# A four-layer graph network on one core: a sixth of the last layer's edge weighting on ScalarE, sorting steps in halves, and two reorderings in the second layer

**Trace summary.** How to read it: one execution, slowest core, us unless ns; L and a number is a source line. 1 busy time by engine, 2 the same in 40 slices (tenths; PEclk the granted TensorE clock), 3 DMA queues, 4 the chain that set the end, 5 groups by cost and what they waited for, 6 DMA issues and landing times.

```text
span 2877.2 us, 43225 instructions
## 1 busy us (share of the span) xinstructions
PE 1876.9 (65%) x15603; PEld 1374.0 (48%) x15603; DVE 2296.7 (80%) x4164; ACT 743.9 (26%) x1489; POOL 1259.4 (44%) x1073
## 2 busy tenths in 40 slices
PE   4753999998989733333333333333348599989995
PEld 2542555555456413233332332222324488889884
DVE  7888655142369879999999999999935999999997
ACT  3212444201047421111111111111114444444442
POOL 2002100330004037777777777777767000005996
PEclk8785999999999855555555555555569699999997
DMA  1001211233311025555555555555541000000001
GB/s 49 1 0 44 84 81 80 53 129 124 143 60 47 8 74 150 153 153 156 150 154 149 147 151 145 149 145 150 147 128 29 1 2 2 2 2 25 2 2 46
DMA packets 157136, 238.69 MB, mean 83 GB/s; under 512 B 68462, under 2 KB 85500, under 8 KB 154549
## 3 DMA queue, kind: packets, MB, share of 16 engines
q10 hardware_dynamic: 58176, 105.93, 11.5%
q0 software_dynamic: 32576, 59.60, 8.8%
q1 hardware_dynamic: 66229, 71.03, 7.4%
HBM read 152.80 MB, written 83.65 MB: 82 GB/s over the span
## 4 chain that ended last, share of the span: by engine, by line
PE 37%; POOL 30%; issue 13%; DVE 12%; DMA 6%; ACT 2%; POOLq 0%; SPq 0%; DVEq 0%; ACTq 0%
POOL shared L693 21%; POOL T L721 8%; PE bank L1018 7%; PE bank L891 7%; PE bank L1174 5%; PE bank L1167 5%; PE bank L894 3%; DVE sort_memory L1614 3%; DMA shared<-table,idx 3%; DVE sort_memory L1615 3%; PE bank L867 2%; DMA idx<-m_dram 2%; PE bank L1121 1%; PE bank L820 1%; PE bank L1148 1%
## 5 line engine op out<-in xcount | busy, mean ns | idle before, releaser
L693 POOL DMA_INDIRECT shared<-table,idx x808 | 813.7, 1007 | 380.1 <-issue 235.8
L974 PE MATMUL bank<-ident,shared 128*128 128x128 f32 x808 | 224.8, 434 | 675.5 <-DMA shared<-table,idx 675.5
L721 POOL DMA_INDIRECT T<-row_scan,last_row x50 | 261.8, 5237 | 652.6 <-DMA row_scan<-T 638.0
L974 PEld LDWEIGHTS bank<-ident,shared 128*128 128x128 f32 x808 | 144.3, 216 | 756.1 <-DMA shared<-table,idx 741.3
L1371 ACT ACTIVATE shared<-bank 128x512 f32<-128x512 f32 x202 | 120.7, 597 | 954.3 <-PE bank L982 947.1
L1174 PE MATMUL bank<-shared,R 128*128 128x216 f32 (+1 forms) x1500 | 343.8, 359 | 0.0
L1909 DVE TENSOR_TENSOR_SCAN shared<-shared,bank 128x512 f32<-128x512 f32 x202 | 258.5, 1280 | 84.9 <-PE bank L974 55.7
L2131 DVE TENSOR_TENSOR R<-R,doubled_memory 99x1368 bf16<-99x1368 bf16 x350 | 300.2, 858 | 0.0
L1167 PE MATMUL bank<-R 99*128 99x75 bf16 x6300 | 279.5, 200 | 25.4 <-issue 15.3
L1167 PEld LDWEIGHTS bank<-R 99*128 99x128 bf16 x6300 | 255.5, 99 | 75.3 <-issue 49.9
L1487 ACT ACTIVATE shared<-bank 128x450 f32<-128x450 f32 x350 | 196.0, 563 | 298.1 <-PE bank L1167 296.5
(11 more groups left out here) (376 smaller groups left out, 2994.9 us busy)
## 6 DMA issues: line engine op xcount, KB each, us to landing
shared<-restart_max ACTq DMA_DIRECT2D x202, 256.0 KB, 3.7
scan<-shared ACTq DMA_DIRECT2D x202, 256.0 KB, 3.3
shared<-count_dram SPq DMA_DIRECT2D x10, 2812.5 KB, 10.0
count_dram<-shared SPq DMA_DIRECT2D x7, 2812.5 KB, 10.0
shared<-table,idx POOLq DMA_INDIRECT x808, 3.3
idx<-m_dram SPq DMA_DIRECT2D x202, 2.0 KB
T<-keep_rows SPq DMA_DIRECT2D x2, 1575.0 KB, 6.6
row_scan<-T SPq DMA_DIRECT2D x12, 256.0 KB, 3.3
```

Source lines behind the costliest of these rows:

```text
L693: pool.indirect_dma_start(rows[:, s, j, :], None, table_dram, bass.IndirectOffsetOnAxis(ap=idx[s][:, j:j + 1], axis=0))\
L721: pool.indirect_dma_start(whole_rows[:, t, :], None, row_scan, bass.IndirectOffsetOnAxis(ap=last_row[:, t:t + 1], axis=0))\
L974: mm = pe.transpose(bank[s][:, j:512:4], rows[:, s, j, :], ident[:, :])
```

**Starting point.**

- median of three runs: 2881.03 us
- the profiled execution: 2879.04 us, span 2877.2 us
- busy: VectorE / TensorE / GpSimd / ScalarE: 80% / 65% / 44% / 26%
- weighting, L2131 (VectorE): 350 times, 858 ns mean
- builds, L1167 (TensorE): 6300 times; idle before them 25.4 us
- pack evictions, L1487 (ScalarE): 350 times, 563 ns mean
- gathers, L693 (GpSimd): 808 times, 1007 ns mean; idle before them 380.1 us, 235.8 of it issue

**Task.**

```python
def _L1_gnn_ref(x, edge_index, W, b, gamma, beta):
    row, col = ...            # the edges and a loop at each node
    h = x @ W.T + b
    deg = segment_sum(ones, row)
    norm = (deg ** -0.5)[row] * (deg ** -0.5)[col]
    agg = segment_sum(norm[:, None] * h[row], col)
    out = relu(agg)
    ...                       # layer norm with gamma and beta
    return out + x

def _L3_gnn_ref(x, edge_index, edge_weight, W):
    out = x @ W
    row, col, ew = ...        # the edges, and a loop of weight 1 at each node
    degree = segment_sum(ew, row) + 1.0
    d = where(isinf(degree ** -0.5), 0, degree ** -0.5)
    norm = d[row] * ew * d[col]
    return segment_sum(out[col] * norm[:, None], row)

x = layernorm(x + L0(x)); x = layernorm(x + L1(x))
x = layernorm(x + L2(x)); x = layernorm(x + L3(x))
```

**Change tried.** Four things. In the last layer VectorE weights five of the six chunks of a pack; ScalarE weights the sixth by three activations with a scale of one value per partition, a pack ahead of its evictions, and TensorE waits for both. The code matrix is laid out chunk by chunk for this. In the second layer the first five packs of a group are made before the long scan rather than behind it, and the scaling with relu of the sums moves from VectorE to ScalarE. In the sort with weights, the three 1024-wide VectorE instructions of a step across partitions become six 512-wide ones.

```diff
@@ ScalarE, second layer
+            for g in range(G):
+                act.wait_ge(v_taken, VJ["agg1", g] + 1)
+                for t in tiles(g):
+                    relu = act.activation(R3[:, t, :], R3[:, t, :], ACT.Relu, scale=nv[:, DIS, t:t + 1])
+                relu.then_inc(rectified, 1)
@@ ScalarE, last layer
+            def last_chunk_weighted(n):
+                q = n // WPACKS * WG + n % WPACKS // WP
+                low, code, found = wpacks[n % WRING]
+                act.wait_ge(wlow_ready[n % WRING], n // WRING + 1)
+                for k in range(3):
+                    weight = last_weights[n // WPACKS][0:CE, k, n % WPACKS:n % WPACKS + 1]
+                    last = act.activation(code[0:CE, PACK - 1, k, :], found[0:CE, PACK - 1, :], ACT.Copy, scale=weight)
+                last.then_inc(wlast_ready, 1)
...
             act.wait_ge(parts_ready, 2)
+            for kind in range(2):
+                act.activation(last_weights[kind][0:CE, :, :], weight_parts[kind][0:CE, :, PACK - 1:CHUNKS0:PACK], ACT.Copy)\
+                    .then_inc(last_weights_known, 1)
+            act.wait_ge(last_weights_known, 2)
+            last_chunk_weighted(0)
             for q in range(2 * WG):
                 if q + 1 < 2 * WG:
                     double_weighted(q + 1)
                 if q >= 2:
                     act.wait_ge(wsums_ready, q - 1)
                 for i, n in enumerate(packs_of(q)):
+                    if n + 1 < 2 * WPACKS:
+                        last_chunk_weighted(n + 1)
                     act.wait_ge(wbuilt, n + 1)
@@ TensorE, last layer, weighted_build(n)
                 pe.wait_ge(wcode_ready[n % WRING], n // WRING + 1)
+                pe.wait_ge(wlast_ready, n + 1)
@@ VectorE, sort, a step across partitions
-                    step(dve.scalar_tensor_tensor(keys[new][:, :], other_key, -1.0, keys[cur][:, :], ALU.mult, ALU.min))
+                    for half in (slice(0, SF // 2), slice(SF // 2, SF)):
+                        least = dve.scalar_tensor_tensor(keys[new][:, half], other_key[:, half], -1.0, keys[cur][:, half],
+                                                         ALU.mult, ALU.min)
+                    step(least)
...
@@ VectorE, second layer
             group_of_one_hots(1, packs1, RG, 0, skip=OH)
+            group_of_one_hots(0, packs1, RG + 1, 0, stop=OH)
             dve.wait_ge(keep_all_loaded, 16)
             dve.wait_ge(z_taken, 3 * RG)
             dve.tensor_tensor_scan(T1[:, 0:RG * RC], keep_all[:, 0:RG * RC], T2[:, 0:RG * RC], 0.0, ALU.mult, ALU.add)\
                 .then_inc(rows_scanned, 1)
+            group_of_one_hots(0, packs1, RG + 1, 0, skip=OH)
...
             for g in range(G):
                 take(("agg1", g), lambda b: dve.tensor_tensor(grows(R3, g), b, grows(whole_rows, g), ALU.add))
-                dve.wait_ge(v_taken, VJ["agg1", g] + 1)
-                for t in tiles(g):
-                    scaled = dve.tensor_scalar(R3[:, t, :], R3[:, t, :], nv[:, DIS, t:t + 1], 0.0, ALU.mult, ALU.max)
-                step(scaled)
-                stats_of(R3, g)
+                if g:
+                    dve.wait_ge(rectified, g)
+                    stats_of(R3, g - 1)
+            dve.wait_ge(rectified, G)
+            stats_of(R3, G - 1)
@@ VectorE, last layer, weighted_one_hots(q, n)
-                shape = (CE, 3, PACK, CW // 2, 2)
-                dve.tensor_tensor(code[0:CE, :, :, :].rearrange("p k c (f two) -> p k c f two", two=2),
+                shape = (CE, PACK - 1, 3, CW // 2, 2)
...
+                dve.tensor_tensor(code[0:CE, 0:PACK - 1, :, :].rearrange("p c k (f two) -> p c k f two", two=2),
...
```

More of the change, by code:

```diff
@@ L274, in gnn_kernel @@
         weight_parts = [of_chunks[i][:, 2:5, :] for i in range(2)]
+        last_weights = [flat(coef[i])[:, 0:3 * WPACKS].rearrange("p (k n) -> p k n", k=3) for i in range(2)]
         weights_turned = [shared[:, a:a + CHUNKS0] for a in (8192, 8192 + CHUNKS0)]
@@ L286, in weighted_pack @@
             return (bits[:, 0:WLOW].rearrange("p (c f) -> p c f", c=PACK),
-                    bits[:, WLOW:WLOW + 3 * WCODE].rearrange("p (k c f) -> p k c f", k=3, c=PACK),
+                    bits[:, WLOW:WLOW + 3 * WCODE].rearrange("p (c k f) -> p c k f", k=3, c=PACK),
                     bits[:, WLOW + 3 * WCODE:WLOW + 4 * WCODE].rearrange("p (c f) -> p c f", c=PACK))
@@ L425, in gnn_kernel @@
         scales_ready, tiles_normed = sem("scales_ready"), sem("tiles_normed")
+        rectified, wlast_ready = sem("rectified"), sem("wlast_ready")
+        last_weights_known = sem("last_weights_known")
         out_stored = sem("out_stored")
@@ L1166, in weighted_build @@
                     for k in range(3):
-                        mm = pe.matmul(bank[4 + n % CBANKS][:, c * CT:(c + 1) * CT], low[0:CE, c, :], code[0:CE, k, c, 0:CT],
+                        mm = pe.matmul(bank[4 + n % CBANKS][:, c * CT:(c + 1) * CT], low[0:CE, c, :], code[0:CE, c, k, 0:CT],
                                        start=k == 0, stop=k == 2)
@@ L1458, in double_weighted @@
                 for k in range(5):
-                    act.activation(doubled_weighted[q % 2][0:CE, 0:n, k, :, :], of_chunks[kind][0:CE, k, a:a + n * PACK]
+                    whole = doubled_weighted[q % 2][0:CE, 0:n, :, :, :]
+                    into = whole[:, :, k, :, :] if k < 2 else whole[:, :, 2:5, :, :].rearrange("p n k c two -> p n (k c two)")\
+                        .rearrange("p n (c k two) -> p n c k two", k=3, two=2)[:, :, :, k - 2, :]
+                    act.activation(into, of_chunks[kind][0:CE, k, a:a + n * PACK]
                                    .rearrange("p (n c o) -> p n c o", c=PACK, o=1).to_broadcast((CE, n, PACK, 2)), ACT.Copy)\
@@ L1568, in exchange @@
                         across(loads[0], other_load, s - 10)
-                    step(dve.scalar_tensor_tensor(keys[new][:, :], other_key, -1.0, keys[cur][:, :], ALU.mult, ALU.min))
+                    for half in (slice(0, SF // 2), slice(SF // 2, SF)):
+                        least = dve.scalar_tensor_tensor(keys[new][:, half], other_key[:, half], -1.0, keys[cur][:, half],
+                                                         ALU.mult, ALU.min)
+                    step(least)
                     if with_loads:
-                        step(dve.tensor_tensor(above[:, :], keys[cur][:, :], keys[new][:, :], ALU.is_gt))
-                        step(dve.copy_predicated(loads[0], above[:, :], other_load))
+                        for half in (slice(0, SF // 2), slice(SF // 2, SF)):
+                            larger = dve.tensor_tensor(above[:, half], keys[cur][:, half], keys[new][:, half], ALU.is_gt)
+                        step(larger)
+                        for half in (slice(0, SF // 2), slice(SF // 2, SF)):
+                            moved = dve.copy_predicated(loads[0][:, half], above[:, half], other_load[:, half])
+                        step(moved)
                     flip_partitions(new, pair_sign[:, s - 10:s - 9] if s > 10 else bit_sign[:, 0:1])
@@ L1780, in one_hots, with group_of_one_hots @@
                         .then_inc(pack_ready[u], 1)
-            def group_of_one_hots(i, packs, g, before, skip=0):
+            def group_of_one_hots(i, packs, g, before, skip=0, stop=RS):
                 dve.wait_ge(doubled_ready, g * 2 + 2)
-                for n in range(skip, RS):
+                for n in range(skip, stop):
                     if before is not None or n >= OH:
@@ L2028, in _ @@
                 .then_inc(rows_scanned, 1)
-            with dve.Fori(0, RG // 2) as h:
+            group_of_one_hots(0, packs1, RG + 1, 0, skip=OH)
+            group_of_one_hots(1, packs1, RG + 2, 0)
+            with dve.Fori(1, RG // 2) as h:
                 group_of_one_hots(0, packs1, h * 2 + (RG + 1), 0)
@@ L2129, in weighted_one_hots @@
                 dve.wait_ge(dve_step, steps[0])
-                shape = (CE, 3, PACK, CW // 2, 2)
-                dve.tensor_tensor(code[0:CE, :, :, :].rearrange("p k c (f two) -> p k c f two", two=2),
-                                  found[0:CE, :, :].rearrange("p (o c) (f two) -> p o c f two", o=1, two=2).to_broadcast(shape),
-                                  of_pack[:, 2:5, :, :].rearrange("p k c (o two) -> p k c o two", o=1).to_broadcast(shape),
+                shape = (CE, PACK - 1, 3, CW // 2, 2)
+                weights = doubled_weighted[q % 2][0:CE, n - packs_of(q)[0], 2:5, :, :].rearrange("p k c two -> p (k c two)")                    .rearrange("p (c k two) -> p c k two", k=3, two=2)[:, 0:PACK - 1, :, :]
+                dve.tensor_tensor(code[0:CE, 0:PACK - 1, :, :].rearrange("p c k (f two) -> p c k f two", two=2),
+                                  found[0:CE, 0:PACK - 1, :].rearrange("p c (o f two) -> p c o f two", o=1, two=2).to_broadcast(shape),
+                                  weights.rearrange("p c k (o two) -> p c k o two", o=1).to_broadcast(shape),
```

**Forecast.** VectorE paced the last layer before; afterwards TensorE's stalls on ScalarE at group ends were to eat VectorE's 42 us saving. Sum: 2881 + 7 (last layer) - 4 - 5 (second layer) - 2 (sort) = 2877 us, range 2858 to 2893.

**Effect.** New time over old: 1.0111, so slower.

The changed kernel takes 2914.81 us (2912.93 to 2917.49, four runs), the kernel before 2880.86 us (2877.55 to 2883.14) beside it: a ratio of 1.0111, with an interval of 1.0096 to 1.0125. It is 34 us slower; 2877 us was forecast, with a range up to 2893 us.

The account below looks back on a forecast made before the run.

Parts of the forecast that it names:

- VectorE's saving: Last layer: VectorE's largest instruction shrinks about 0.12 us a pack, 42 us over 350 packs, not expected to show.
- the wait itself: Last layer, group's end: second pack starts about 2.4 us after the products' end, TensorE has 0.61 us work, 1.8 us lost.
- The first step that failed: Last layer: TensorE needs 17.0 us for a group of 12 builds (0.61 us each) and 50 products (six in 1.17 us).
- The second step that failed: Last layer: TensorE's wait loses 1.8 us in each of 28 groups, making 18.8 us a group.
- The forecast had 7: Last layer: about 7 us longer than before, the 42 us being eaten and the stage starting later.
- The other parts: Outside the last layer: gains of 4 us (early packs), 5 us (scaling on ScalarE) and 2 us (halved sorting steps).
- the five packs made ahead of the scan: Second layer: five packs made before the 6.72 us scan keep TensorE at work while it runs, about 4 us gained.
- The relu on ScalarE: Second layer: moving 0.88 us of scaling a group from VectorE to ScalarE gains about 5 us over 6.25 groups.
- The gathers beside the sort: Sort: halved steps lie beside gathers running without a gap on GpSimd; 2 us gained.
- The named way to slower: Last layer: waits between ScalarE's small activations make its pack as long as TensorE's; about 2895 us; slower overall 0.32.
- The price named for a hidden wait: Last layer: if the stall at group ends is hidden, VectorE's saving shows and the kernel takes about 2850 us.

**Why the prediction was wrong.**

**The main cause.** In the last layer ScalarE's weighting of the sixth chunk stands behind its work at a group's end, and TensorE waits for it: 1.81 us idle at the start of each group, 51.0 us between 2290 and 2870 us of the span. With the weighting moved one pack earlier, and nothing else changed, the kernel took 2854.57 us instead of 2914.81. With the last layer as before and the rest of the change kept it took 2865.55 us, so the last layer alone costs about 49 us.

**What was right: VectorE's saving is not the gain, because TensorE takes over as the bound.** The prediction put the saving at 0.12 us a pack, 42 us in all, and did not expect to see it. VectorE's weighting fell from 858 to 747 ns, and VectorE then waited 80.2 us for TensorE. Even with the weighting moved ahead, the ScalarE help is worth only 11 us (2854.57 against 2865.55 us).

**What was right: the wait itself.** It was put at 1.8 us a group, from the doubling's 1.16 us and an estimated 0.25 us for each scaled activation. The trace shows 1.81 us idle, and three activations from 2756.60 to 2757.35 us, 0.25 us each. Counted from start to start the wait costs a little more, 1.97 us: the second build begins 2.60 us behind the first (2426.17 to 2428.77), where 0.63 would do and the prediction had 2.4.

**The first step that failed: TensorE's own time for a group.** It was summed as 12 builds of 0.61 us and 50 product rows of 0.195 us, 17.0 us. The 0.195 is a sixth of a run of six; four rows take 0.81 us, and most packs have four. Where TensorE ran without a wait in the kernel before, a build with four rows took 1.43 us (2298.31 to 2299.74) and one with six 1.79 (2299.74 to 2301.53), so eight, three and one build alone (0.62) make 17.4 us. In the change they take 1.445, 1.80 and 0.64: 17.6 us, and with eight unused products put into each wait 20.60 - 2.99 = 17.61 us remained. That is a term mis-sized by 0.6 us. With the wait at 1.97 us a group at the upper clock is 19.56 us long, where the forecast had 18.8, hardly longer than the 18.68 us before: 0.76 us more, 21 us over 28 groups. A build alone takes 0.62 us with the last layer as before and 0.635 in the change; whether the new layout of the code matrix or the added wait ahead of each build does that, no run shows.

**The second step that failed: the clock was left out.** The prediction priced the wait at its own length. In the change about every second group (11 of 21) also runs its next two packs with the granted clock at its lower level of 1.2 GHz instead of 2.4 GHz (0.54 over 3.7 us behind one such wait) and is 21.2 us long instead of 19.56. With four unused products added behind each group's first build, so that 0.27 us of the wait stayed idle, the clock held 1.00 from 2400 to 2500 us where the change has 0.95, and the ratio to the kernel before fell from 1.0111 to 1.0041: 20 us. The Trainium skill says in "TensorE: Matmul & The Clock Gate", section "What's actually happening", that the throttled state is the default and that activity releases it; the two clock levels and the gain from added work agree.

**The sum.** Wait 28 x 1.97 = 55.2 us; clock 20.2; TensorE's pace in place of VectorE's, 28 x (17.6 - 18.68) = -30.2; a later start of the second group, about 6 us (its first build begins 20.2 us behind the last instruction that splits the weights, 14.1 before). Together 51 us by estimate, where the last layer alone cost about 49. The forecast had 7; the two failed steps are 21 and 20 us of the difference.

**What was mis-sized the other way.** The other parts were given 11 us and bring about 17 (ratio 0.9941 with the last layer as before). In the second layer the five packs made ahead of the scan bring about 4.5 us (4 was forecast): the step behind the group sums starts at 977.75 instead of 983.40 us, and 1.2 us of that was there ahead of the scan. The relu on ScalarE brings about 5.5 (5 forecast): the normalization behind it starts at 991.94 instead of 1003.10 us. The gathers beside the sort span 1053.3 us from first to last instead of 1058.7, and one takes 1000 ns instead of 1007: 5.3 us where 2 was given. In all five traces with the halved steps they span 1050.3 to 1053.3 us. That the halves are the reason is likely, but no run did them alone.

**The named way to slower was another one.** It had ScalarE so full that a stall is never caught up. ScalarE caught up: later in each group it waits for TensorE again, 0.15 us a pack (2749.43 us). The price of 2895 us was nearer, for another reason. The price named for a hidden wait, 2850 us, came close to the 2854.57 us with the weighting moved earlier, where 0.36 us of wait a group was left.

**What to carry to other kernels.**

An engine that takes over a share of another's work runs its instructions in order, so look at everything that stands ahead of the new work in that order, at the ends of groups above all, and make the new work early enough that no other engine waits for it; here one pack of lead more was worth 60 us. Price a wait of TensorE with the clock that it may cost behind it, and read TensorE's own pace from whole groups in which it did not wait (17.4 us in the kernel before), not from a sum of two rates (17.0). The Trainium skill advises in "Perfetto Trace Analysis", section "Optimizing Scalar/DVE Operations", that work may go to ScalarE when VectorE is saturated; in this kernel that gained 11 us with the right order and lost 49 with the wrong one.

**What the runs showed of the hardware.**

Behind waits of 1.81 us the granted clock fell in about half of the groups and not in the others; behind waits of 0.27 us it stayed at 1.00 in the stretch of 100 us that was compared, and those groups took 19.56 to 19.60 us. One f32 product of 216 columns is two rows in the trace, 0.37 us together (eight took 2.99 us).

GpSimd's gathers in the last layer showed something else. Before the change the first of 25 lasted 206.29 us, and VectorE was busy for 206.26 us of them; after it, with VectorE pausing for TensorE, all 25 took 30.2 us. The two lines are of the timeline before and of the timeline after:

```profile
2621.07 206.29 POOL L721 DMA_INDIRECT T<-row_scan,last_row  x1 [395.72 <-DMA row_scan<-T]
```

```profile
2637.66 0.99 POOL L724 DMA_INDIRECT T<-row_scan,last_row  x1 [429.38 <-DMA row_scan<-T]
```

With the last layer put back the first again took 206.31 us, and with the weighting moved one pack earlier, VectorE busy for 97.25 of the 100 us from 2600 us on, it took 3.10. The Trainium skill tells in "SBUF — State Buffer", section "SBUF: two separate sides", that GpSimd cannot write the descriptors of its DMAs while VectorE runs an instruction in a two-port mode. The 206 us look like such a lockout, but nearly all of VectorE's work beside them was TENSOR_TENSOR in bf16, and no run here shows that this holds the port. It cost next to nothing here, since only 1.1 us of waits in the end of the kernel before came from these gathers.
